# Layer 3 in quarters of the batch with VectorE transposing the scores, and the sequence loads, mask load and store in four parts

## The chip, the core and the metric

The kernel runs on one core of one Trainium2 chip. The core has TensorE (PE in the profile; PEld is its weight load), VectorE (DVE), ScalarE (ACT), GpSimd (POOL) and SyncE (SP). SP here only issues transfers; 16 DMA engines carry them out. The metric is the device time of one execution in microseconds (us).

## The reference

For a batch of 512, a sequence of 200 steps and 64 features, all in float32:

```python
tgt = concat([target broadcast over the steps, pos], -1) @ proj_w + proj_b     # 512 x 200 x 64
din = concat([tgt, seq, tgt - seq, tgt * seq], -1)                             # 512 x 200 x 256
h = sigmoid(din @ w1 + b1)                                                     # 80 units
h = sigmoid(h @ w2 + b2)                                                       # 40 units
score = (h @ w3 + b3)[..., 0]                                                  # 512 x 200
score = where(mask == 0, -1e9, score)
attn = softmax(score, axis=-1)
y = einsum('bs,bsd->bd', attn, seq)                                            # 512 x 64
```

Sigmoids are computed as tanh, with the halves and the shifts folded into weights and biases.

## The kernel before

**Two copies of the sequence.** The network needs the features on the partitions, the weighted sum at the end needs the batch on them. So the 26 MB sequence is read from device memory twice. The tiles `squares` get it in *groups* of 8 steps (25 groups, four transfers of 256 KB each, each transfer to one quarter of 32 partitions, in runs of 32 floats, that is 128 bytes). VectorE transposes them in blocks of 32 by 32 (L685, one instruction for a *quad* of 4 steps, two quads to a group). The tiles `seq_sb` get it in *blocks* of 16 steps (13 blocks, the last of 8), in natural layout: 128 partitions, each with 4 batch rows of 16 x 64 floats, that is 4 KB runs, one transfer of 2 MB for a block (L265, L272).

**One cycle of the main loop** handles a group. TensorE runs layer 1 for the first 64 units of a quad (L454, twice a cycle), layer 1 for the last 16 units of a group (L464, into the bank `pB`), layer 2 of the group before (L480, L487). VectorE transposes (L685), forms the products with the target (L692), and adds the target's part of layer 1 to what TensorE wrote (L822, L829). ScalarE does the tanh (L316, L354, L325). All operands are float32, and each matmul leaves two records in the trace.

**Every second cycle ends a block** of 16 steps. Layer 3 (`layer3`, L491) then turns the 8 saved tiles `G` (each 2 steps by 512 batch rows) into scores in `pB`: 8 matmuls of 512 columns over four column quarters of the array, so that each 32 rows of `pB` get the scores of a quarter of the steps. ScalarE copies them to SBUF with the bias b3 (`copy_rows`, L332), TensorE transposes them in four 128 x 128 pieces (`transpose_scores`, L508), and VectorE does the masked running softmax (`softmax_step`, L805 to L816) on 128 x 64. GpSimd multiplies a block of `seq_sb` with the exponentials and sums over its steps in a tree (L651 to L666). The last blocks are shared with VectorE and TensorE (L742 to L791, L529, L542). Layer 3 stands between the second L454 and L487 of its cycle; L464 behind it needs `pB` back from `copy_rows`.

**What sets the order.** Each engine has a list written out by hand and runs it in order; semaphores join the lists. SP has one list too: four `squares` transfers for each group and, after groups 5, 7, 9, ..., 23, one block of `seq_sb`. Then it waits, for the rings: a `squares` tile comes free when the group four before it is transposed (`s_x1`, L256), a `seq_sb` tile when GpSimd has multiplied the block two before (`s_mix`, L264, L268). At the start the first four quads have transfers of 128 KB, nine on SP, three on ACT, four on POOL (L253, L286, L288, L633). At the end one transfer stores the result (L275).

**Batch order.** `seq_sb`, the mask, the accumulators and the result have batch row q * 128 + p on partition p. `squares`, and so all of the network, have batch row r * 16 + k at column k * 32 + r (with j for k // 4 below). `copy_rows` permutes the columns on its way, since the two orders differ.

## Time and profile before

| what | value |
|---|---|
| time, median of 2 runs | 274.23 us (272.22 to 276.24) |
| the profiled execution's own time | 274.77 us |
| its span, first to last instruction | 273.0 us |
| TensorE busy | 261.1 us (96%) |
| VectorE busy | 224.6 us (82%) |
| GpSimd busy | 204.1 us (75%) |
| ScalarE busy | 157.4 us (58%) |
| queue 1 (SP's transfers) | 52.31 MB, 87.2% of 16 engines' span |
| granted TensorE clock | full in all 40 slices |

The busy shares are of the whole span. TensorE's is the highest, but its matmuls overlap and their ends are modelled, so that 96% does not say on its own that nothing else sets the time. "us to landing" is the time from the start of a transfer's issue to its last byte. The GB/s line cuts the asked stretch into 40 equal slices and gives what the DMA engines moved in each.

### The profile page before, as it was taken

What the parts mean: (1) busy time and instruction counts of PE and PEld (TensorE: products, weight loads), DVE (VectorE), ACT (ScalarE), POOL (GpSimd) and SP (SyncE); (2) the same over time, 40 slices, a digit from 0 to 9 for tenths busy, and PEclk for the clock granted to TensorE, in tenths of its full rate; (3) what the DMA queues carried; (4) which work ended last, traced back from release to release, by engine and by line L of the source; (5) the groups of instructions that cost most, each with busy time, mean ns of one, the idle gap of its engine ahead of it and who ended that gap; (6) DMA issues with size and microseconds to landing.
All of it is one profiled execution on the core that took longest, in us unless ns stands there. A gap on an engine that the chain in (4) does not pass through costs nothing.

```text
span 273.0 us, 5786 instructions
## 1 busy us (share of the span) xinstructions
PE 261.1 (96%) x2230; PEld 86.6 (32%) x2230; DVE 224.6 (82%) x317; ACT 157.4 (58%) x267; POOL 204.1 (75%) x142
## 2 busy tenths in 40 slices
PE   7997999999999999999999999999999899999884
PEld 4751323322332323223233223223323232232252
DVE  2869999698896986986996897979969769856794
ACT  2523764774765575567547738656855655677611
POOL 8750000199799799799897997996997997999470
PEclk9999999999999999999999999999999999999999
DMA  6999999999798999999999999999998999970401
GB/s 108 172 195 177 162 150 248 240 164 305 145 166 230 240 151 299 178 168 319 173 153 337 146 203 308 145 194 294 157 274 200 166 305 172 334 316 0 153 3 22
DMA packets 212515, 53.71 MB, mean 197 GB/s; under 512 B 205144, under 2 KB 205704, under 8 KB 212488
## 3 DMA queue, kind: packets, MB, share of 16 engines
q1 hardware_dynamic: 208112, 52.31, 87.2%
q10 hardware_dynamic: 3800, 0.48, 1.2%
q0 software_dynamic: 576, 0.56, 1.0%
q8 instruction: 18, 0.29, 0.4%
q14 instruction: 9, 0.07, 0.1%
HBM read 53.20 MB, written 0.13 MB: 195 GB/s over the span
## 4 chain that ended last, share of the span: by engine, by line
SPq 48%; PE 31%; DVE 8%; DMA 6%; issue 5%; ACT 1%; POOL 0%; DVEq 0%; POOLq 0%; ACTq 0%
SPq L243 44%; PE pA L454 9%; DMA squares<-in_L_rec_sequence_emb 6%; PE pB L464 5%; SPq L265 4%; PE pL L480 4%; PE pL L487 3%; DVE X L685 3%; PE pA L383 2%; PE pB L501 2%; DVE X L692 2%; PE pL L529 1%; DVE HidA L822 1%; PE pT L394 1%; ACT G L325 1%
## 5 line engine op out<-in xcount | busy, mean ns | idle before, releaser
L662 POOL TENSOR_TENSOR mix<-mix 128x520 f32<-128x520 f32 (+5 forms) x48 | 95.6, 1992 | 4.5
L316 ACT ACTIVATE HidA<-HidA,VA 128x512 f32<-128x512 f32 x100 | 67.0, 724 | 33.9 <-DVE HidA L822 33.9
L651 POOL TENSOR_TENSOR mix<-seq_sb,E 128x4096 f32<-128x4096 f32 (+2 forms) x12 | 76.2, 6348 | 5.2 <-ACT E L348 4.9
L325 ACT ACTIVATE G<-pL,bias 128x512 f32<-128x512 f32 x100 | 60.6, 688 | 28.8 <-PE pL L487 28.8
L692 DVE SCALAR_TENSOR_TENSOR X<-pT,P_pair,X 128x512 f32<-128x512 f32 x100 | 69.6, 737 | 0.2
L685 DVE STREAM_TRANSPOSE X<-squares 128x1024 f32<-128x1024 f32 x50 | 61.8, 1237 | 5.0 <-DMA squares<-in_L_rec_sequence_emb 4.9
L822 DVE TENSOR_TENSOR HidA<-pA,UA 128x1024 f32<-128x1024 f32 x50 | 59.6, 1192 | 5.3 <-PE pA L454 5.1
L454 PE MATMUL pA<-X,w_seq 64*64 64x512 f32 x400 | 53.6, 606 | 4.2 <-DVE HidA L822 4.1
L454 PE MATMUL pA<-X,w_sb 64*64 64x512 f32 x400 | 52.1, 589 | 0.0
L464 PE MATMUL pB<-X,wB 128*32 128x512 f32 x400 | 48.1, 598 | 0.0
L480 PE MATMUL pL<-HidA,w2A 64*64 64x512 f32 x400 | 47.5, 590 | 0.0
L829 DVE TENSOR_TENSOR HidB<-pB,UB 128x512 f32<-128x512 f32 x25 | 17.3, 691 | 26.3 <-PE pB L464 26.3
L649 POOL MEMSET masked<- 128x64 f32 x11 | 1.7, 151 | 49.2 <-ACT E L348 36.0
L487 PE MATMUL pL<-HidB,w2B 32*128 32x512 f32 x200 | 28.5, 640 | 0.0
L332 ACT ACTIVATE rows<-pB,bias 128x512 f32<-128x512 f32 x11 | 7.6, 687 | 29.3 <-PE pB L501 29.3
L454 PEld LDWEIGHTS pA<-X,w_sb 64*64 64x64 f32 x400 | 15.7, 133 | 27.2 <-issue 27.2
L480 PEld LDWEIGHTS pL<-HidA,w2A 64*64 64x64 f32 x400 | 15.1, 133 | 28.1 <-issue 23.8
L454 PEld LDWEIGHTS pA<-X,w_seq 64*64 64x64 f32 x400 | 11.7, 131 | 33.0 <-issue 22.7
L464 PEld LDWEIGHTS pB<-X,wB 128*32 128x32 f32 x400 | 10.4, 109 | 34.0 <-issue 25.7
L501 PE MATMUL pB<-G,w3s 128*32 128x512 f32 x176 | 21.2, 598 | 0.0
L354 ACT ACTIVATE HidB<-HidB,VB 128x512 f32<-128x512 f32 x25 | 18.2, 729 | 2.2 <-DVE HidB L829 2.2
L487 PEld LDWEIGHTS pL<-HidB,w2B 32*128 32x128 f32 x200 | 7.8, 182 | 20.6 <-issue 19.8
(130 smaller groups left out, 144.5 us busy)
## 6 DMA issues: line engine op xcount, KB each, us to landing
seq_sb<-in_L_rec_sequence_emb SPq DMA_DIRECT2D x12, 2048.0 KB, 9.9
squares<-in_L_rec_sequence_emb SPq DMA_DIRECT2D x92, 256.0 KB, 4.9
squares<-in_L_rec_sequence_emb SPq DMA_DIRECT2D x9, 128.0 KB, 3.7
seq_sb<-in_L_rec_sequence_emb SPq DMA_DIRECT2D x1, 1024.0 KB, 5.5
squares<-in_L_rec_sequence_emb POOLq DMA_DIRECT2D x4, 128.0 KB, 5.5
mask_i<-in_r_mask SPq DMA_DIRECT2D x1, 400.0 KB, 5.7
squares<-in_L_rec_sequence_emb ACTq DMA_DIRECT2D x3, 128.0 KB, 4.2
tgt_sb<-in_L_rec_target_emb SPq DMA_DIRECT2D x1, 128.0 KB, 2.3
```

What stands on the lines that cost most here:

```text
L243: queue.dma_start(squares[g % SQRING][j * TILE:(j + 1) * TILE, :, :, :], seq_sq[i, h, :, :, 4 * g:4 * g + 4, :]).then_inc(s_sq[g % SQRING] ...
L316: last = nc.scalar.activation(h, h, ACT.Tanh, scale=0.5, bias=VA[:, 4 * u + i:4 * u + i + 1])
L325: nc.scalar.activation(G[p % NG][:, :], pL2[p % 4][:, :], ACT.Tanh, scale=0.5, bias=bias2[:, 0:1])\
L454: last = nc.tensor.matmul(pA[k * HALF:(k + 1) * HALF, i * 512:(i + 1) * 512], w[half, :], x(2 * u + k)[half, :], start=(x is x1), stop=(x ...
L464: last = nc.tensor.matmul(pB[32 * j:32 * j + 32, :], wB_2d(n), x(4 * g + j), start=(n == 0), stop=(n == 1))
L480: nc.tensor.matmul(pL2[2 * k + r][i * HALF:(i + 1) * HALF, :], w2A[half, :], HidA[u % NZA][half, i, :], start=True, stop=False)
L487: last = nc.tensor.matmul(pL2[j][:, :], w2B[quarter, :, :].rearrange("k a m -> k (a m)"), HidB[g % NZB][quarter, :], start=False, stop=True)
L651: nc.gpsimd.tensor_tensor(mix[:, 0:k, 0:n, 0:D], seq_sb[c % RING][:, 0:k, 0:n, :], e[:, 0:k, 1:n + 1].unsqueeze(3).to_broadcast([P, k, n, ...
L662: nc.gpsimd.tensor_tensor(mix[:, 0:k, 0:n, :], mix[:, 0:k, 0:n, :], mix[:, 0:k, n:2 * n, :], ALU.add)\
L685: nc.vector.transpose(X1[g % 2][:, 2 * k:2 * k + 2, :], source).then_inc(s_x1, 1)
L692: nc.vector.scalar_tensor_tensor(out=X2[p % NX][:, :], in0=pT[:, :], scalar=P_pair[:, p:p + 1], in1=X1[p // 4 % 2][:, p % 4, :], op0=ALU.a ...
L822: nc.vector.tensor_tensor(HidA[u % NZA][:, :, :], pA[:, :].rearrange("p (i b) -> p i b", i=2), UA[:, :].unsqueeze(1).to_broadcast([P, 2, 5 ...
```

## The change

Layer 3 is rewritten, and the rest follows from it.

- **Layer 3.** Each of the 8 matmuls of 512 columns becomes four of 128 columns (32 for a block): column quarter j of the array gets the 128 batch columns of quarter j and all 8 tiles `G` in turn. So the scores land with 32 rows of steps by 128 batch columns for each quarter, in a bank of layer 2 (`pL2[0]`) and no longer in `pB`. It moves behind `layer1_last` of the same cycle.
- **Scores.** VectorE transposes the 128 x 128 of scores in 32 x 32 blocks, within the bank. `copy_rows` on ScalarE and `transpose_scores` on TensorE go, and with them the waits of TensorE on `s_rows`. The bias b3 is no longer added to the scores; what is preset for masked steps becomes -1e9 minus b3, which leaves the softmax as it is. GpSimd's preset is now an addition that reads `bias3` in place of a memset.
- **Batch order.** The transposed scores have batch row r * 16 + j * 4 + q on partition j * 32 + r. `seq_sb`, the mask and the result take this order. It is not one access pattern over 128 partitions, so each block of `seq_sb`, the mask and the store are four transfers of 32 partitions each. Runs in `seq_sb` stay 4 KB; the store's become 1 KB from 256 bytes, the mask's 3200 bytes from 800.
- **The first cycles.** Quad 3 is loaded by SP (two parts) and ACT (two parts, behind its setup) and no longer by POOL. On VectorE, the third L822 comes ahead of the products of quad 3, and in the second cycle quad 4's transposition and products move behind L829.

The diff, cut to its core:

```diff
-    PPT = BLK // 2 // NT
+    PPT = BLK // 2
...
-    seq_v = seq.rearrange("(q p) s d -> p q s d", p=P)
+    seq_v = seq.rearrange("(r j q) s d -> j r q s d", j=NT, q=Q)
...
         def bank3(c):
-            return {NBLK - 2: pA[:, 512:1024], NBLK - 1: pL2[0]}.get(c, pB)
-
-        def bank_st(c):
-            return {NBLK - 2: pA[:, 512:1024], NBLK - 1: pL2[1]}.get(c, pL2[0])
+            return pA[:, 512:1024] if c == NBLK - 2 else pL2[0]
...
-            for u, squares_of_it in ((0, 2), (1, 3), (2, 4)):
+            for u, squares_of_it in ((0, 2), (1, 3), (2, 4), (3, 2)):
...
+            def load_block(c):
+                n = steps_of(c)
+                for j in range(NT):
+                    sp.dma_start(seq_sb[c % RING][j * TILE:(j + 1) * TILE, :, 0:n, :],
+                                 seq_v[j, :, :, c * BLK:c * BLK + n, :]).then_inc(s_seq[c % RING], 16)
...
-                    sp.dma_start(mask_i[:, :, :], mask_v).then_inc(s_mask, 16)
+                    for j in range(NT):
+                        sp.dma_start(mask_i[j * TILE:(j + 1) * TILE, :, :], mask_v[j]).then_inc(s_mask, 16)
...
-                    sp.dma_start(seq_sb[c % RING][:, :, :, :], seq_v[:, :, c * BLK:(c + 1) * BLK, :])\
-                      .then_inc(s_seq[c % RING], 16)
+                    load_block(c)
...
             sp.wait_ge(s_fin, 2)
-            sp.dma_start(out_v, result[:, :, :]).then_inc(s_out, 16)
-            sp.wait_ge(s_out, 16)
+            for j in range(NT):
+                sp.dma_start(out_v[j], result[j * TILE:(j + 1) * TILE, :, :]).then_inc(s_out, 16)
+            sp.wait_ge(s_out, 16 * NT)
...
+            for j in range(2, 4):
+                load_first(act, 3, j)
...
-            def layer3(c, groups):
+            def layer3(c):
+
+                if c == NBLK - 2:
+                    pe.wait_ge(s_za, NQ)
                 if c < NBLK - 2:
-                    pe.wait_ge(s_zb, groups)
+                    pe.wait_ge(s_g, last_pair(c) + 2)
                 else:
-                    pe.wait_ge(s_za, NQ)
-                pe.wait_ge(s_g, last_pair(c) + 1)
-                per = pairs_of(c) // NT
-                for k in range(per):
+                    pe.wait_ge(s_g, last_pair(c) + 1)
+                for k in range(pairs_of(c)):
+                    p = c * BLK // 2 + k
+                    columns = G[p % NG][:, :]
                     for j in range(NT):
-                        p = c * BLK // 2 + j * per + k
-                        last = nc.tensor.matmul(bank3(c)[j * TILE:(j + 1) * TILE, :], w3s[:, k, :], G[p % NG][:, :],
-                                                start=(k == 0), stop=(k == per - 1))
+                        last = nc.tensor.matmul(bank3(c)[j * TILE:(j + 1) * TILE, 0:P],
+                                                w3s[:, k, :], columns[:, j * P:(j + 1) * P], start=(k == 0),
+                                                stop=(k == pairs_of(c) - 1))
                 last.then_inc(s_l3, 1)
...
                 if n < NGRP:
-                    if c is not None:
-                        pe.wait_ge(s_rows, c + 1)
                     layer1_last(n)
-                    if c is not None:
-                        pe.wait_ge(s_g, 4 * g + 1)
-                        transpose_scores(c)
-            layer3(NBLK - 2, NGRP)
-            layer3(NBLK - 1, NGRP)
-            transpose_scores(NBLK - 2)
-            transpose_scores(NBLK - 1)
+                c = block_of_last_group(n - L3_LAG)
+                if c is not None and n < NGRP:
+                    layer3(c)
+            layer3(NBLK - 2)
+            layer3(NBLK - 1)
...
+            def preset(r):
+
+                nc.gpsimd.tensor_scalar(masked[r][:, :, 1:BLK + 1], bias3[:, :].unsqueeze(2).to_broadcast([P, Q, BLK]),
+                                        NEG_INF, None, ALU.add).then_inc(s_fill, 1)
...
-                dve.wait_ge(s_st, c + 1)
+                dve.wait_ge(s_l3, c + 1)
+                nc.vector.transpose(bank3(c)[:, P:2 * P], bank3(c)[:, 0:P]).then_inc(s_soft, 1)
+                dve.wait_ge(s_soft, SOFT * c + 1)
                 dve.wait_ge(s_fill, c + 1)
```

**SP, from the fourth group on.** Names: `squares` the 32-partition tiles, `seq_sb` a block. Before:

```order
7 L243 DMA squares<-in_L_rec_sequence_emb 32x64x32 x12
8 L265 DMA seq_sb<-in_L_rec_sequence_emb 128x4x1024
9 L243 DMA squares<-in_L_rec_sequence_emb 32x64x32 x8
10 L265 DMA seq_sb<-in_L_rec_sequence_emb 128x4x1024
11 L243 DMA squares<-in_L_rec_sequence_emb 32x64x32 x8
```

With the change, at the same place:

```order
7 L237 DMA squares<-in_L_rec_sequence_emb 32x64x32 x12
8 L252 DMA seq_sb<-in_L_rec_sequence_emb 32x4x1024 x4
9 L237 DMA squares<-in_L_rec_sequence_emb 32x64x32 x8
10 L252 DMA seq_sb<-in_L_rec_sequence_emb 32x4x1024 x4
11 L237 DMA squares<-in_L_rec_sequence_emb 32x64x32 x8
```

The places in the queue are the same; each block is four transfers to 32 partitions where it was one to 128.

**PE, a cycle that ends a block and the start of the next.** Names: X the transposed steps and products, G the layer 2 outputs, wB and w2B weights for the last 16 units. Before:

```order
60 L501 MATMUL pB<-G,w3s 32x512 x8
61 L487 MATMUL pL<-HidB,w2B 128x512 x4
62 L464 MATMUL pB<-X_1,wB 32x512 x4
63 L464 MATMUL pB<-X_4,wB 32x512
64 L464 MATMUL pB<-X_5,wB 32x512
65 L464 MATMUL pB<-X_6,wB 32x512
66 L464 MATMUL pB<-X_7,wB 32x512
67 L508 MATMUL pL<-ident,rows 128x128 x4
68 L454 MATMUL pA<-X_0,w_seq 64x512 x4
```

With the change:

```order
60 L476 MATMUL pL<-HidB,w2B 128x512 x4
61 L453 MATMUL pB<-X_1,wB 32x512 x4
62 L453 MATMUL pB<-X_4,wB 32x512
63 L453 MATMUL pB<-X_5,wB 32x512
64 L453 MATMUL pB<-X_6,wB 32x512
65 L453 MATMUL pB<-X_7,wB 32x512
66 L492 MATMUL pL<-G,w3s 32x128 x32
67 L443 MATMUL pA<-X_0,w_seq 64x512 x4
```

Layer 3 takes the place of the score transposes, behind L464 (now L453), as 32 short matmuls.

**DVE, the next cycle.** With the change:

```order
60 L812 TENSOR_TENSOR HidB<-pB,UB 128x512
61 L785 STREAM_TRANSPOSE pL<-pL 128x128
62 L790 COPY_PREDICATED masked<-mask_i,pL 128x4x16
63 L793 TENSOR_REDUCE pL<-masked 128x4
64 L797 TENSOR_TENSOR shifted<-masked,pL 128x68
65 L799 COPY masked<-pL 128x4
66 L668 STREAM_TRANSPOSE X_1<-squares 128x1024
```

The small transposition L785 is new; it waits for layer 3, and the softmax and the next quad's transposition stand behind it in the queue.

## Rows read from the trace of the kernel before

**Rows 1.** The page: shares of the chain that ended last, by engine.
```profile
SPq 48%; PE 31%; DVE 8%; DMA 6%; issue 5%; ACT 1%; POOL 0%; DVEq 0%; POOLq 0%; ACTq 0%
```

**Rows 2.** What SP's queue waited for: us in total, times, longest us.
```profile
SPq L270 <- DVE mix_v L742: 19.3, 1, 19.3
...
SPq L243 <- DVE X L685: 2.2, 2, 1.3
```

**Rows 3.** SP's timeline, 75 to 219 us: start us, us, what it issued.
```profile
82.81 1.24 SPq L265 DMA_DIRECT2D seq_sb<-in_L_rec_sequence_emb  x1
...
217.66 1.66 SPq L265 DMA_DIRECT2D seq_sb<-in_L_rec_sequence_emb  x1
```

**Rows 4.** VectorE's timeline from 50 to 60 us, with the idle time before an instruction.
```profile
50.58 0.69 DVE L829 TENSOR_TENSOR HidB<-pB,UB 128x512 f32<-128x512 f32 x1 [2.10 <-PE pB L464]
...
59.40 0.69 DVE L829 TENSOR_TENSOR HidB<-pB,UB 128x512 f32<-128x512 f32 x1 [0.24 <-PE pB L464]
```

**Rows 5.** VectorE's timeline at 69.49 and 233.98 us.
```profile
69.49 0.69 DVE L829 TENSOR_TENSOR HidB<-pB,UB 128x512 f32<-128x512 f32 x1 [2.10 <-PE pB L464]
...
233.98 1.25 DVE L685 STREAM_TRANSPOSE X<-squares 128x1024 f32<-128x1024 f32 x1 [0.76 <-DMA squares<-in_L_rec_sequence_emb]
```

**Rows 6.** DMA rates, 80 to 100 us, 40 slices of 0.5 us; then 120 to 140 us.
```profile
GB/s 209 139 184 195 66 13 14 105 201 255 118 213 360 393 393 393 418 418 418 434 418 279 210 182 49 129 214 200 116 177 193 47 39 152 218 164 83 180 192 144
...
GB/s 168 133 193 225 136 149 168 61 133 115 352 410 426 418 418 434 426 410 410 320 212 204 102 144 187 186 150 192 155 154 196 149 142 167 177 116 180 194 86 14
```

**Rows 7.** DMA rates from 20 to 40 us, in slices of 0.5 us.
```profile
GB/s 140 158 197 172 25 27 108 293 361 238 218 154 143 208 157 93 190 195 125 162 198 162 160 202 92 178 216 164 119 204 180 147 190 127 157 188 191 46 14 140
```

**Rows 8.** SP's and POOL's timelines at the start.
```profile
2.68 9.03 SPq L238 DMA_DIRECT2D squares<-in_L_rec_sequence_emb  x9
11.75 7.97 SPq L243 DMA_DIRECT2D squares<-in_L_rec_sequence_emb  x4
19.77 2.51 SPq L260 DMA_DIRECT2D mask_i<-in_r_mask  x1
...
11.81 5.10 POOL L238 DMA_DIRECT2D squares<-in_L_rec_sequence_emb  x4 [0.30 <-POOL w3s L629]
```

**Rows 9.** TensorE's timeline, 237 to 244 us, in a cycle that ends a block.
```profile
238.36 1.93 PE L501 MATMUL pB<-G,w3s 128*32 128x512 f32 x16
...
243.14 0.66 PE L508 MATMUL pL<-ident,rows 128*128 128x128 f32 x4
243.72 0.66 PE L454 MATMUL pA<-X,w_seq 64*64 64x512 f32 x4
```

**Rows 10.** Short matmuls: 25 columns (chain in order of time), then 192 columns (timeline).
```profile
11.97 0.21 PE pL L415 x8
...
262.60 0.33 PE L529 MATMUL pL<-mix_v,ident 64*64 64x192 f32 x2
...
262.61 0.33 PE L529 MATMUL pT<-mix_v,ident 64*64 64x192 f32 x2
...
262.76 0.33 PE L529 MATMUL pL<-mix_v,ident 64*64 64x192 f32 x2
```

**Rows 11.** What POOL waited for, longest first.
```profile
POOL masked L649 <- DMA seq_sb<-in_L_rec_sequence_emb: 13.2, 9, 1.8
```

**Rows 12.** All engines, 257 to 265 us.
```profile
257.23 0.29 DVE L758 TENSOR_TENSOR acc<-acc,pT 128x130 f32<-128x130 f32 x1
...
259.53 0.23 DVE L805 COPY_PREDICATED masked<-mask_i,pA 128x64 f32<-128x64 int32 x1 [2.02 <-PE pA L508]
...
264.55 2.35 DVE L769 TENSOR_TENSOR mix_v<-seq_sb,pB 128x1024 f32<-128x1024 f32 x2
```

**Rows 13.** SP's timeline at the end: the last block's load and the store.
```profile
254.87 0.37 SPq L272 DMA_DIRECT2D seq_sb<-in_L_rec_sequence_emb  x1
270.58 0.39 SPq L275 DMA_DIRECT2D out_dram<-result  x1
```

**Rows 14.** The page, section 6, the last block's load: KB, us to landing.
```profile
seq_sb<-in_L_rec_sequence_emb SPq DMA_DIRECT2D x1, 1024.0 KB, 5.5
```

More of the change, by code:

```diff
@@ L126, in din_attention_program @@
         G = [sb(f"G{r}", [P, 512]) for r in range(NG)]
-        rows = [sb(f"rows{r}", [P, 512]) for r in range(2)]
+        crossed_sb = [sb(f"crossed_sb{r}", [P, Q * D]) for r in range(2)]
         masked = [sb(f"masked{r}", [P, Q, BLK + 1]) for r in range(2)]
@@ L326, in second_layer @@
                   .then_inc(s_g, 1)
[L328 to L334 removed]
             def exponentials(c):
[L337 removed]
+                act.wait_ge(s_soft, SOFT * c + 4)
                 w = steps_of(c) + 1
@@ L360, in _ @@
                     first_units(2 * n)
-                c = block_of_last_group(n - L3_LAG)
-                if c is not None and c < NBLK - 2:
-                    copy_rows(c)
                 if 0 <= g < NGRP:
@@ L375, in _ @@
                 act.wait_ge(s_crossed, c - SHARED)
-                nc.scalar.activation(rows[c % 2][:, 0:k * D], crossed[c][:, 0:k * D], ACT.Copy).then_inc(s_back, 1)
+                nc.scalar.activation(crossed_sb[c % 2][:, 0:k * D], crossed[c][:, 0:k * D], ACT.Copy).then_inc(s_back, 1)
         @block.tensor
@@ L489, in layer2_last @@
                 last.then_inc(s_l2, 1)
-            def layer3(c, groups):
+            def layer3(c):
+                if c == NBLK - 2:
+                    pe.wait_ge(s_za, NQ)
                 if c < NBLK - 2:
-                    pe.wait_ge(s_zb, groups)
+                    pe.wait_ge(s_g, last_pair(c) + 2)
                 else:
-                    pe.wait_ge(s_za, NQ)
-                pe.wait_ge(s_g, last_pair(c) + 1)
-                per = pairs_of(c) // NT
-                for k in range(per):
+                    pe.wait_ge(s_g, last_pair(c) + 1)
+                for k in range(pairs_of(c)):
+                    p = c * BLK // 2 + k
+                    columns = G[p % NG][:, :]
                     for j in range(NT):
-                        p = c * BLK // 2 + j * per + k
-                        last = nc.tensor.matmul(bank3(c)[j * TILE:(j + 1) * TILE, :], w3s[:, k, :], G[p % NG][:, :],
-                                                start=(k == 0), stop=(k == per - 1))
+                        last = nc.tensor.matmul(bank3(c)[j * TILE:(j + 1) * TILE, 0:P],
+                                                w3s[:, k, :], columns[:, j * P:(j + 1) * P], start=(k == 0),
+                                                stop=(k == pairs_of(c) - 1))
                 last.then_inc(s_l3, 1)
-            def transpose_scores(c):
-                pe.wait_ge(s_rows, c + 1)
-                for q in range(Q):
-                    last = nc.tensor.transpose(bank_st(c)[:, q * P:(q + 1) * P], rows[c % 2][:, q * P:(q + 1) * P],
-                                               ident[:, :])
-                last.then_inc(s_st, 1)
             setup_targets()
@@ L541, in bring_back @@
                     there = slice((1 - h) * HALF, (2 - h) * HALF)
-                    last = nc.tensor.matmul(sums[c][there, 0:k * D], ident[half, half], rows[c % 2][half, 0:k * D],
+                    last = nc.tensor.matmul(sums[c][there, 0:k * D], ident[half, half], crossed_sb[c % 2][half, 0:k * D],
                                             start=False, stop=True)
@@ L567, in _ @@
                     layer1_first(2 * n + 1)
-                c = block_of_last_group(n - L3_LAG)
-                if c is not None and n < NGRP:
-                    layer3(c, n)
                 if 0 <= g < NGRP and n != NGRP - 1:
@@ L631, in _ @@
             pool.wait_ge(s_set, W3_SET)
-            for j in range(4):
-                load_first(pool, 3, j)
+            def preset(r):
+                nc.gpsimd.tensor_scalar(masked[r][:, :, 1:BLK + 1], bias3[:, :].unsqueeze(2).to_broadcast([P, Q, BLK]),
+                                        NEG_INF, None, ALU.add).then_inc(s_fill, 1)
+            pool.wait_ge(s_vset, BIAS_SET)
             for r in range(2):
-                nc.gpsimd.memset(masked[r][:, :, 1:BLK + 1], NEG_INF).then_inc(s_fill, 1)
+                preset(r)
             nc.gpsimd.memset(acc[:, :, :], 0.0).then_inc(s_tree, 1)
@@ L648, in _ @@
                 if c + 2 < NBLK:
-                    nc.gpsimd.memset(masked[c % 2][:, :, 1:BLK + 1], NEG_INF).then_inc(s_fill, 1)
+                    preset(c % 2)
                 k = KEPT.get(c, Q)
@@ L832, in _ @@
             targets_first(0)
-            for n in range(NGRP):
-                if 0 <= n - 1 < NGRP:
+            transpose_quad(2)
+            products(2)
+            targets_first(1)
+            transpose_quad(3)
+            layer2_weights()
+            targets_first(2)
+            products(3)
+            targets_last(0)
+            for n in range(1, NGRP):
+                if n > 1:
                     targets_last(n - 1)
```

59 lines of the change are left out of this document (18 added, 41 removed).

## Prediction

> **What bounds the kernel now.** I read the page, then what SP's queue waited for, then the two timelines whose periods can be compared, then the DMA rates. TensorE's 96% suggests that it is the bound. The chain that ended last says otherwise: SP's queue holds 48% of the span, TensorE 31% [rows 1]. And SP hardly ever waits for a free tile: for `squares` 2.2 us in two waits, and the 19.3 us are one wait at the end, after the stream is over [rows 2]. So from 3 to 230 us SP issues one transfer behind the other, as fast as the DMA side takes them.
>
> The periods of two cycles show how near the two limits are. SP's issues of a `seq_sb` block at 82.81 and 217.66 are seven periods apart: (217.66 - 82.81) / 7 = 19.26 us [rows 3]. Where nothing is late, the compute engines take 18.91 us: L829 at 50.58 and at 69.49 [rows 4, 5]. So the transfers are the slower by 0.35 us a period, the lead of the first groups is eaten up, and at the end VectorE waits for the data (0.76 us at 233.98) [rows 5]. **What is added to the stream of transfers is added to the time; what is taken from TensorE is mostly not taken from it.**
>
> Inside a period the rates have two levels [rows 6]. While a block of `seq_sb` flows, slice after slice stands at 360 to 434 GB/s; while `squares` alone flow, the peaks are 209 to 218 and the mean is lower (the slices above 218 touch a block). A block is 2048 KB, 2.1 MB; at the mean of the full slices, about 405 GB/s, it takes 5.2 us (86 to 91 us, and again 125 to 130 us).
>
> **The change part by part.**
>
> *The blocks of `seq_sb` in four parts, the term that decides.* Bytes and 4 KB runs stay; what changes is that a part goes to 32 partitions. No row of before has long runs to 32 partitions, so the bounds are the two levels. If the run length makes the level, a block still takes 5.2 us: no cost. If the 32 partitions make it, a block flows at the 218 GB/s at which `squares` peak: 2.1 MB / 218 = 9.6 us, 4.4 us more. Which row is nearer? `squares` differ from `seq_sb` in both things. But their ceiling is half of the other level (218 against 405 to 434), which is what half of the ways into the memory would give, while a cost per run would fall there only by accident. And the mask, in runs of 800 bytes to 128 partitions, went at 293 and 361 GB/s between slower slices [rows 7]: a run a fifth as long hardly costs there. I take the upper end, 4.4 us. Ten blocks are issued ahead of the last `squares` (82.81 is the third of them, 217.66 the tenth), so the last `squares` come 10 x 4.4 = **44 us later**.
>
> The Trainium skill has a rule for this place (SBUF — State Buffer, "Door 1: The DMA port swizzle"): 32 partitions of a quarter reach only 8 of the memory's 16 DMA ports, and a transfer to partitions 0 to 31 measured 189 GB/s where one to all 128 measured 328; two transfers to two halves are said to run one after the other. The trace neither shows nor contradicts this, since its only 32-partition transfers have short runs. By the rule a block costs what I took, about 44 us over the stream; by the run-length reading nothing.
>
> Two smaller effects of the parts pull opposite ways. Between transfers of `squares` the rate dips (under 150 in every third or fourth slice), by eye some 0.3 us each, three more dips a block: up to +0.9. Around a block the engines starve (13 and 14 GB/s at 82.5 us, 49 at 92 us [rows 6]), and an earlier first part could fill that: up to -1.5. I take 0 and keep -15 to +9 us for the range.
>
> *The place of the first quads, the mask.* SP gets two more of its 128 KB transfers: 9.03 / 9 = 1.0 us each, +2. POOL's four no longer run beside SP's first group, which took 7.97 us for four [rows 8], against (19.26 - 5.2) / 2 = 7.0 for four later: -1. ScalarE's two parts come in their place, half of that: +0.5. The mask took SP 2.51 us in one; in four I take the same. Sum **+1.5 us**. The new order of VectorE's first cycles lets TensorE start its third quad earlier, but the next data still come when SP's stream brings them: 0, since the waits for the stream cover it. If they did not, it would be worth about one instruction of 1.2 us.
>
> *TensorE.* The four score transposes go: L508 starts at 243.14 and L454 behind it at 243.72, so 0.58 us a block [rows 9]. Layer 3 streams the same columns (8 x 512 against 32 x 128), but in 64 records. The bounds: 8 records of 25 columns took 0.21 us, 26 ns each, so 64 x 26 = 1.7 us; a transpose of 128 columns on the whole array takes 0.58 / 4 = 145 ns with its weight load, on four column quarters side by side 36 ns, so 2.3 us. With 192 columns, four records start every 0.16 us, 40 ns each [rows 10]; in proportion to the columns 128 give 27, and with a little for the weights 30 ns: 1.9 us, as L501 now (1.9). So TensorE gains some 0.5 us a block, 12 or 13 times, about 6 us in all, of which in the stretch that the transfers bound nothing arrives. The cover is the wait for `squares`; without it, see the rivals.
>
> *VectorE.* One transposition of 128 x 128 a block: an eighth of the columns of L685 (1.25 [rows 5]) is 0.15 us, and a short instruction here takes 0.23 (L805 [rows 12]); I take 0.25 us. More important is the wait that it adds: it needs layer 3, which now ends 1.9 us after L464, while L829 ahead of it ends 0.7 us after L464. VectorE stands for 1.2 us, with the softmax and the next quads' work queued behind it. But it stood for 2.10 us ahead of L829 in the same place before [rows 5], as layer 3 was then ahead of L464; that idle moves and shrinks. In the softmax cycle VectorE had 0.24 us of slack [rows 4]; 0.25 for the transposition and 0.58 less on TensorE leave about nothing. Hidden while the transfers bound, late by a few tenths a block if they don't.
>
> *ScalarE and GpSimd.* ScalarE loses 13 copies of 0.7 us; at 58% busy that is worth nothing until the tail. GpSimd's preset costs perhaps 0.2 us more, inside the 1.5 us it waits for each block (13.2 us in nine [rows 11]).
>
> *The tail after the last `squares`.* One block's transposes fall in it, -0.5. Before, the softmax of block 11 started at 259.53, behind copy and transposes; now it can start when layer 3 is done (255.14 + 1.9, as the page's L501 there) and VectorE is free (257.23 + 0.29 = 257.52), with the transposition at 257.8: **-1.7 us** [rows 12]. The last load (1024 KB) is issued at 254.87 and took 5.5 us [rows 13, 14]; at half rate it takes 2.2 us more and four issues of 0.4 us, so it lands near 263.5, or 263.0 with the 0.5 taken off. L769 needs it at 264.55 - 2.2 = 262.3: +0.7. The store in four issues of 0.39 us: +1.2 [rows 13]. Sum **-0.3 us**.
>
> **Sum**, against the profiled execution's own 274.8 us (0.5 above the median of 274.2): 274.8 + 44 + 1.5 - 0.3 = 320.0, that is **319.5 us** against the median.
>
> **The rivals.**
>
> *A: the parts run at 218 GB/s (the forecast), 319.5 us.* With the two smaller effects 304 to 330. For it: the ceiling at half. Chance 0.67.
>
> *B: the parts overlap in part*, since engines that are ahead write another quarter than those behind. At some 300 GB/s a block takes 7.0 us, 1.8 more: 274.2 + 18 + 1.5 - 0.5 = 293 us, between 284 and 304. For it: right behind the mask a slice stands at 238 [rows 7], so two transfers can share the engines for a moment. Chance 0.12.
>
> *C: the run length made the level; the blocks cost what they did.* The transfers still bound at 19.26 us, TensorE's gain vanishes behind them: 274.2 + 1.5 - 1.0 (the tail without half rate) = 275 us, 270 to 280. For it: nothing excludes it but the half. Chance 0.10.
>
> *D: as C, and the starving around a block goes, because its first part starts flowing while the others are issued.* It decides once the stream's period falls by more than 0.9 us, below TensorE's new 18.4 (18.91 - 0.5). Then ten periods gain 19.26 - 18.4 each, 8.6 us: 274.7 - 8.6 = 266 us, faster by 3%, 260 to 268. For it: 1.5 us of nearly no transfers a period [rows 6]. Against: C's premise, and more. Chance 0.11.
>
> **The numbers.** Predicted 319.5 us. From 284 to 330 us lie A but for a little and B, 0.78; the forecast's own range is 304 to 330. A measurement of this kernel tells 2% (5.5 us) from no change. Faster by over 2%: D, 0.11. Within 2%: C, 0.09. Slower: A, B and the upper end of C, 0.80.
>
> **What the profile after would show.** Right: while a block flows, slices at 200 to 220 GB/s and none near 400; a period of SP's blocks of 23 to 24 us in place of 19.26; VectorE waiting 3 to 5 us a period for `squares` ahead of its large transposition; TensorE busy for under 85% of the span. Layer 3's 64 records in 1.7 to 2.3 us with L454 right behind. Wrong: slices at 400 in the four-part loads (C or D; then the period tells which of the two). TensorE's granted clock was full in every slice; now it would stand idle for several us in each period. If the clock then fell, the work behind each gap would take longer, and it would cost only what is more than the 23.7 - 18.4 = 5.3 us of room in a period.

## The result, and the profile after

The changed kernel takes **316.58 us** (median of 11 runs, 314.99 to 319.88), the kernel before 277.22 us (10 runs, 272.22 to 280.03; the two of the table above are among them): ratio **1.1525**, 95% interval 1.1436 to 1.1614. The ratio of the two medians is 1.142. Forecast A gave 319.5 us with a range of its own of 304 to 330. Ratios here and below leave out runs that the chip disturbed for either kernel; medians are of all runs.

The page of the changed kernel, sections 1, 2, 3, 4 and 6:

```profile
PE 267.1 (85%) x2778; PEld 99.9 (32%) x2778; DVE 230.8 (73%) x330; ACT 149.8 (48%) x254; POOL 201.9 (64%) x138
...
PEclk9999999979979979989989989989999968999998
...
q1 hardware_dynamic: 210144, 52.57, 92.7%
...
SPq 82%; PE 6%; DMA 5%; issue 3%; DVE 3%; ACT 0%; DVEq 0%
...
seq_sb<-in_L_rec_sequence_emb SPq DMA_DIRECT2D x48, 512.0 KB, 8.9
```

SP's queue held 48% of the chain that ended last [rows 1]; now it holds 82%. Queue 1 moved 52.57 MB, before 52.31: the 0.26 MB more are the two 128 KB transfers of quad 3 that POOL issued before; the rest is the same. TensorE is no longer at full clock throughout (the 6s, 7s and 8s in PEclk).

What the engines waited for, in us, times, longest:

```profile
POOL masked L613 <- DMA seq_sb<-in_L_rec_sequence_emb: 85.1, 10, 35.8
...
DVE X L668 <- DMA squares<-in_L_rec_sequence_emb: 40.0, 14, 5.3
PE pA L443 <- DVE HidA L805: 37.1, 15, 5.0
...
DVE HidB L812 <- PE pB L453: 9.8, 23, 1.3
```

VectorE stands for `squares` (L668, L685 before) for 40.0 us, and TensorE stands behind VectorE for 37.1. GpSimd's wait for blocks was 13.2 us before [rows 11]. The wait ahead of L812 shrank, as the step on VectorE said (2.10 us each time before [rows 4, 5]).

DMA rates, 80 to 100 us, 40 slices of 0.5 us, against the first line of [rows 6]:

```profile
GB/s 185 176 169 53 12 56 164 218 146 113 156 184 184 193 159 162 192 151 69 175 216 167 158 202 152 134 202 131 20 108 188 336 262 229 197 197 229 197 197 229
```

No slice of a block stands near 400. The block starts at about 95.5 us with one slice of 336 and goes on at 197 to 262. In slices of the same width from 40 to 260 us the highest is 352.

SP's timeline of the changed kernel (start us, us, what it issued), then three rows of the kernel before that did not stand ahead of the prediction:

```profile
2.67 12.23 SPq L232 DMA_DIRECT2D squares<-in_L_rec_sequence_emb  x11
14.94 6.55 SPq L237 DMA_DIRECT2D squares<-in_L_rec_sequence_emb  x4
21.53 3.03 SPq L262 DMA_DIRECT2D mask_i<-in_r_mask  x4
24.61 19.60 SPq L237 DMA_DIRECT2D squares<-in_L_rec_sequence_emb  x12
44.24 2.83 SPq L252 DMA_DIRECT2D seq_sb<-in_L_rec_sequence_emb  x4
...
91.53 3.80 SPq L252 DMA_DIRECT2D seq_sb<-in_L_rec_sequence_emb  x4
...
256.63 2.81 SPq L252 DMA_DIRECT2D seq_sb<-in_L_rec_sequence_emb  x4
...
273.04 25.24 SPq L252 DMA_DIRECT2D seq_sb<-in_L_rec_sequence_emb  x12
310.87 1.73 SPq L275 DMA_DIRECT2D out_dram<-result  x4
```

```profile
22.32 19.35 SPq L243 DMA_DIRECT2D squares<-in_L_rec_sequence_emb  x12
41.71 1.60 SPq L265 DMA_DIRECT2D seq_sb<-in_L_rec_sequence_emb  x1
...
230.56 24.68 SPq L272 DMA_DIRECT2D seq_sb<-in_L_rec_sequence_emb  x3
```

These cut the extra time in three. To the first block: 44.24 - 41.71 = +2.5 us. Over ten blocks, to the end of the last `squares`: (273.04 - 44.24) - (230.56 - 41.71) = 228.8 - 188.85 = **+40.0 us**. Behind that: (314.2 - 273.04) - (273.0 - 230.56) = -1.3 us. Together 41.2, the difference of the spans.

### The profile page after: what moved, and what is told of

Read it like the earlier page. It is cut to its first block, busy times and chain, and to the rows that moved or that the text cites. A ratio compares the mean times of both kernels' runs of the same rounds, so it can differ in the third digit from the quotient of the medians.

```text
span 314.2 us, 6883 instructions
## 1 busy us (share of the span) xinstructions
PE 267.1 (85%) x2778; PEld 99.9 (32%) x2778; DVE 230.8 (73%) x330; ACT 149.8 (48%) x254; POOL 201.9 (64%) x138
## 3 DMA queue, kind: packets, MB, share of 16 engines
q1 hardware_dynamic: 210144, 52.57, 92.7%
## 4 chain that ended last, share of the span: by engine, by line
SPq 82%; PE 6%; DMA 5%; issue 3%; DVE 3%; ACT 0%; DVEq 0%
SPq L237 66%; SPq L252 10%; SPq L232 4%; DMA squares<-in_L_rec_sequence_emb 3%; DMA seq_sb<-in_L_rec_sequence_emb 2%; PE pA L443 2%; PE pB L453 1%; PE pL L514 1%; SPq L262 1%; PE pL L476 1%; DVE mix_v L726 1%; PE pL L492 1%; PE pL L469 1%; DVE X L675 0%; DVE HidA L805 0%
## 5 line engine op out<-in xcount | busy, mean ns | idle before, releaser
L645 POOL TENSOR_TENSOR mix<-mix 128x520 f32<-128x520 f32 (+5 forms) x48 | 95.5, 1989 | 4.5
L443 PE MATMUL pA<-X,w_seq 64*64 64x512 f32 x400 | 59.0, 659 | 38.8 <-DVE HidA L805 37.1
L668 DVE STREAM_TRANSPOSE X<-squares 128x1024 f32<-128x1024 f32 x50 | 61.9, 1237 | 40.0 <-DMA squares<-in_L_rec_sequence_emb 40.0
L613 POOL TENSOR_SCALAR masked<-bias 128x64 f32<-128x64 f32 x13 | 4.8, 370 | 94.9 <-DMA seq_sb<-in_L_rec_sequence_emb 85.1
L443 PE MATMUL pA<-X,w_sb 64*64 64x512 f32 x400 | 59.1, 656 | 0.0
L453 PE MATMUL pB<-X,wB 128*32 128x512 f32 x400 | 48.1, 598 | 0.0
L443 PEld LDWEIGHTS pA<-X,w_seq 64*64 64x64 f32 x400 | 11.6, 137 | 72.4 <-issue 61.2
L476 PE MATMUL pL<-HidB,w2B 32*128 32x512 f32 x200 | 31.6, 706 | 0.0
L443 PEld LDWEIGHTS pA<-X,w_sb 64*64 64x64 f32 x400 | 18.1, 145 | 29.4 <-issue 29.4
L812 DVE TENSOR_TENSOR HidB<-pB,UB 128x512 f32<-128x512 f32 x25 | 17.3, 691 | 9.8 <-PE pB L453 9.8
L492 PEld LDWEIGHTS pL<-G,w3s 128*32 128x32 f32 x736 | 20.5, 110 | 7.5 <-issue 6.6
L492 PE MATMUL pL<-G,w3s 128*32 128x128 f32 x736 | 22.3, 273 | 0.7 <-ACT G L327 0.7
L453 PEld LDWEIGHTS pB<-X,wB 128*32 128x32 f32 x400 | 10.4, 109 | 36.3 <-issue 36.3
L476 PEld LDWEIGHTS pL<-HidB,w2B 32*128 32x128 f32 x200 | 8.7, 203 | 25.9 <-issue 24.3
```

The costliest lines, as they stand in the source:

```text
L443: last = nc.tensor.matmul(pA[k * HALF:(k + 1) * HALF, i * 512:(i + 1) * 512], w[half, :], x(2 * u + k)[half, :], start=(x is x1), stop=(x ...
L453: last = nc.tensor.matmul(pB[32 * j:32 * j + 32, :], wB_2d(n), x(4 * g + j), start=(n == 0), stop=(n == 1))
L492: last = nc.tensor.matmul(bank3(c)[j * TILE:(j + 1) * TILE, 0:P], w3s[:, k, :], columns[:, j * P:(j + 1) * P], start=(k == 0), stop=(k == ...
L645: nc.gpsimd.tensor_tensor(mix[:, 0:k, 0:n, :], mix[:, 0:k, 0:n, :], mix[:, 0:k, n:2 * n, :], ALU.add)\
L668: nc.vector.transpose(X1[g % 2][:, 2 * k:2 * k + 2, :], source).then_inc(s_x1, 1)
```

## The experiments

Theory A: all of it is the blocks' transfers, because 32 partitions of a quarter take the DMA engines twice as long a byte. Rivals: the number of transfers costs, or narrow transfers as such, or another part of the change.

**The four parts alone, in the kernel before.**

```diff
-sp.dma_start(seq_sb[c % RING][:, :, 0:n, :], seq_v[:, :, c * BLK:c * BLK + n, :])
+for j in range(NT):
+    part = slice(j * TILE, (j + 1) * TILE)
+    sp.dma_start(seq_sb[c % RING][part, :, 0:n, :], seq_v[part, :, c * BLK:c * BLK + n, :])
```

> The kernel before, with each block of seq_sb loaded in four transfers of 32 partitions, batch order and all else as before. Theory 1 (32 partitions halve the rate of a transfer, and the transfers bound the kernel): blocks flow at 200 to 220 GB/s, 4.4 us more for each of ten, SP's period 23.6 us, time 274 + 44 = 318 us (ratio 1.14 to 1.17). Theory 2 (layer 3's new place, VectorE's wait for it and the reordered cycles cost the time, the loads are innocent): 274 to 280 us, blocks at 400 GB/s.

315.56 us, ratio 1.1371 (1.133 to 1.1412), a little under the 1.14 to 1.17 expected. Nothing else of the change is in this kernel, and it is within about 1 us of the changed kernel. So the parts suffice.

**Four parts of 128 partitions**, one batch quarter `q` each: as many transfers, the same bytes and runs.

```diff
+for q in range(Q):
+    sp.dma_start(seq_sb[c % RING][:, q, 0:n, :], seq_v[:, q, c * BLK:c * BLK + n, :])
```

> The kernel before, with each block of seq_sb loaded in four transfers of 512 KB that each go to all 128 partitions (one batch quarter q each). As many transfers as in the changed kernel, but each wide. Theory 1 (the width of the destination decides): 400 GB/s, 272 to 280 us. Rival (the number of transfers decides, each with its own start and end): as e1_parts32, about 318 us.

275.99 us, ratio 0.9974 (0.9936 to 1.0011). Four transfers in place of one cost nothing.

**Two parts of 64 neighbouring partitions.**

> The kernel before, with each block of seq_sb loaded in two transfers of 64 partitions (0 to 63, 64 to 127). Rate in proportion to the partitions, up to all of it at 64 (32 gave about 214 GB/s in the changed kernel, so 64 would give 400): 274 to 278 us. Half of the ways into the memory for any transfer within one half of the partitions: 214 GB/s as with 32, 312 to 318 us. The Trainium skill (SBUF - State Buffer, Door 1: The DMA port swizzle) expects the second, since partitions 0 to 63 reach the same 8 ports as 0 to 31.

315.69 us, ratio 1.1365 (1.1299 to 1.1431): as slow as 32. DMA rates from 80 to 100 us, of the kernels with parts of 32, of 128 and of 64 partitions in this order:

```profile
GB/s 103 206 182 144 170 222 87 188 212 78 14 45 197 217 134 134 195 149 140 172 195 170 196 235 124 262 311 221 205 229 180 238 188 213 270 246 221 197 238 188
```

```profile
GB/s 124 168 157 84 166 195 172 34 63 190 216 180 173 311 393 287 410 418 418 410 410 418 353 265 214 108 55 176 203 152 141 184 182 47 161 195 126 14 86 195
```

```profile
GB/s 89 205 209 131 142 194 108 146 212 143 17 21 128 217 196 131 170 207 180 185 159 180 178 122 92 111 238 319 238 221 221 188 238 180 221 246 238 188 238 188
```

In the first and third line the block begins with one high slice (311, 319) and goes on at 180 to 270; in the second it stands at 410 to 418.

**Is it the number of partitions, or which ones?** The first experiment with part j on every fourth partition.

```diff
-    part = slice(j * TILE, (j + 1) * TILE)
+    part = slice(j, 128, NT)
```

> The first experiment (315.6 us: the kernel before, each block in four transfers of 32 partitions, in runs of 4 KB) with one change: part j covers partitions j, j+4, j+8, ..., j+124 in place of 32 neighbours. Number of partitions, bytes, run length, number and order of the transfers stay the same. Theory 'count': a transfer to fewer than 128 partitions runs at 214 GB/s whatever partitions they are; the slices of the blocks read 180 to 250 GB/s and the time is 312 to 319 us. Theory 'place': the rate belongs to which partitions are written at the same time, and 32 spread over all 128 go as fast as all 128; the slices read 380 to 430 GB/s and the time is 275 to 280 us, as in the second experiment. In between: 32 spread partitions reach the paths of all but fewer of each, slices near 300, time near 295. I give 'place' 0.6, 'count' 0.3.

283.85 us, ratio 1.0366 (1.0322 to 1.041). Its DMA rates, 120 to 140 us:

```profile
GB/s 185 184 136 159 189 146 197 192 180 184 170 63 13 117 229 311 385 393 352 287 197 295 328 385 386 324 259 194 115 89 66 132 213 186 129 153 203 161 172 176
```

Still 32 partitions a transfer, yet slices of 385 to 393. Which partitions are written decides, not how many; 'place' holds, though the time is a little above its 275 to 280, and the slices dip between 197 and 295 in the middle of a block. That rest, about 1.3 us a period ((226.49 - 82.50) / 7 = 20.57 by SP's timeline, against 19.26), I did not take apart.

**Do two quarters of different halves help each other?** First the order 0, 2, 1, 3 in one queue.

> The first experiment (315.6 us) with the order of the four transfers of a block changed from partitions 0-31, 32-63, 64-95, 96-127 to 0-31, 64-95, 32-63, 96-127, all from SP. If neighbours in one queue run after one another, the order does nothing: slices at 180 to 250 GB/s and 314 to 317 us. If they overlap in part and only neighbours in the same half get in each other's way, the slices rise to 280 and more and the time falls to 285 to 305 us. I expect the first, 0.8.

315.77 us, ratio 1.1219 (1.1141 to 1.1298) in a session where the kernel before took 281.29: in us as the first experiment. Then parts 2 and 3 from ScalarE's queue.

> The kernel before with each block in four transfers of 32 partitions, as in the first experiment (315.6 us), but parts 2 and 3 (partitions 64 to 127) of every block except the last are issued by ScalarE, in its own queue, while SP issues parts 0 and 1. It tells whether the low rate belongs to the partitions that one moment's transfers cover, or to one queue. Theory 'set': transfers that cover partitions 0-63 and 64-127 at the same time use the destination paths of all 128 and add up; where the two queues' parts lie side by side the slices read 350 to 430 GB/s, and the time comes to 276 to 290 us, depending on how well they line up. Theory 'limit': about 214 GB/s is the most that transfers narrower than 128 partitions get together, whatever set they cover; the slices stay at 190 to 250 and the time at 308 to 318 us. I give 'set' 0.5.

326.85 us, ratio 1.1566 (1.1464 to 1.1667), slower than either theory. The two halves hardly met: SP issued its parts at 90.14, ScalarE's own list let it issue only at 96.01, and its parts then ran beside `squares`. The queues' share of the 16 engines' time from 122 to 126 us (packets, MB, share), and the rate over 100 to 120 us (last column):

```profile
q10 hardware_dynamic: 174, 0.65, 77.5%
q1 hardware_dynamic: 1555, 0.20, 42.0%
```

```profile
100.00:120.00 20.00, 16.68 (x136) 4.57 (x132) 14.17 (x17) 8.06 (x14) 13.57 (x7) 0.91 1.00 176
```

With both queues at work the engines are full and move 0.85 MB in 4 us, 213 GB/s. In this stretch parts and `squares` side by side do not add. Whether two halves of the same block would, stays open; this run did not test it.

**The rest of the change without the narrow transfers.** The old batch order and the wide loads and store stay; ScalarE writes `G` permuted, and layer 3 reads the columns of each quarter with a stride.

```diff
-nc.scalar.activation(G[p % NG][:, :], pL2[p % 4][:, :], ACT.Tanh, ...)
+nc.scalar.activation(G[p % NG][:, :].rearrange("u (r k) -> u r k", k=SQ),
+                     pL2[p % 4][:, :].rearrange("u (k r) -> u r k", r=TILE), ACT.Tanh, ...)
...
-columns = G[p % NG][:, :]
+columns = G[p % NG][:, :].rearrange("u (q j r) -> u j q r", j=NT, r=TILE)
```

> The changed kernel with the wide loads back: ScalarE writes G in batch order (the permuting read that copy_rows had, 0.69 us as without), layer 3's matmul for quarter j reads four runs of 32 columns, so that the transposed scores stand in the old batch order, and each block, the mask and the result are one transfer again. If the transfers bound as before (period 19.26 us) the gain of layer 3 stays hidden but for the tail: 271 to 274 us (ratio 0.98 to 0.99). If an earlier start of layer 3's successors also fills the stream's gaps: 264 to 268 (0.96 to 0.97). If the broken reads slow layer 3 (over 2.3 us for its 64 records) or the permuting tanh is slower than 0.69 us: 275 or more.

278.1 us, ratio 1.0004 (0.9965 to 1.0043). The permuting tanh takes 688 ns as before and layer 3 1.86 us, but my 271 to 274 us was wrong: this kernel is bound by the stream of transfers too, and in its trace the stream is slower. SP's blocks at 81.20 and 222.89 are (222.89 - 81.20) / 7 = 20.24 us apart. Three of the seven periods make the difference (22.48, 21.13 and 20.59 us; the others are 19.01 to 19.85). Its DMA rates, 80 to 100 us:

```profile
GB/s 203 149 144 203 162 198 171 171 149 229 369 401 426 377 410 401 418 426 369 241 204 107 29 25 25 25 17 14 38 183 213 175 150 206 122 12 81 202 199 143
```

Behind the block the engines run nearly dry for some 3.5 us, before for under 1 us at 92 us [rows 6]. In these 20 us the longest issue of a `squares` transfer held SP for 9.8 us, in the kernel before for 6.9. Such a long period is not this version's alone: the kernel before has one too, 22.07 us from its block at 60.74, with 8 to 15 GB/s for 2 us from 70.5 on. Whether the three long periods belong to the version or to the execution that was traced is not shown: the kernel before, run alongside, took 277.16 us, as long as this version, while its trace is of an execution of 274.77.

**The compute alone.** Only the first two blocks are loaded; the later ones' work reads what these left, so the weighted sums are not the reference's. First the kernel before, then the version above.

```diff
-sp.dma_start(seq_sb[c % RING]..., seq_v...)      # every block
+if c < RING: sp.dma_start(seq_sb[c % RING]..., seq_v...)
```

> The kernel before, with only the first two blocks of seq_sb loaded; the later ones use what lies in the two tiles, so the weighted sums are of the wrong steps. It takes 11 of 13 blocks out of the stream of transfers and leaves all compute. If the stream bounds the kernel before (theory): VectorE no longer waits for squares, the period of L829 is 18.91 us throughout, time some 5 us less than before, 268 to 271 (ratio 0.97 to 0.98). If compute bounds it: 274 (ratio 1.00).

274.09 us, ratio 0.9798 (0.9729 to 0.9866), its period 18.91 us throughout. The ratio is the expected one, the time is not: 268 to 271 us were expected, and 274 stood there for the rival. The kernel before took 279.25 us when run alongside; at another time it took 273.6 us (13 runs), as much as this one. So the 2% are not a fixed price of the stream. The two traces give it without this drift. The first and the last L829 of the kernel before, then of this one:

```profile
24.22 0.68 DVE L829 TENSOR_TENSOR HidB<-pB,UB 128x512 f32<-128x512 f32 x1
...
252.26 0.69 DVE L829 TENSOR_TENSOR HidB<-pB,UB 128x512 f32<-128x512 f32 x1 [0.63 <-PE pB L464]
```

```profile
27.10 0.68 DVE L829 TENSOR_TENSOR HidB<-pB,UB 128x512 f32<-128x512 f32 x1
...
251.56 0.69 DVE L829 TENSOR_TENSOR HidB<-pB,UB 128x512 f32<-128x512 f32 x1 [0.63 <-PE pB L464]
```

That is 228.04 us against 224.46: in the execution that was traced the stream costs the kernel before 3.6 us. The loads left out come after the first L829, so that its 2.9 us later start is a difference of executions and not of the edit.

> The same omission in e4_merged, which has the new layer 3 and the wide loads. In e4_merged two cycles took 18.53 us where nothing was late, against 18.91 before. If the gain of layer 3 is real and only hidden by the stream: 12 x 0.38 + 1.7 in the tail = 6 us below e5_before_light, 262 to 266 (ratio to before 0.95 to 0.96). If the new waits take the gain back: equal to e5_before_light.

268.31 us, ratio 0.9594 (0.9513 to 0.9675); period 18.53 us but for one of 19.65. In time it is above the expected 262 to 266, as the one before it was; the 6 us between the two came out as 5.8. So what the change takes from the engines is worth 5.8 us, once no transfer is late: 0.38 us a period and the rest at the ends.

**The changed kernel with the same loads left out.**

> The changed kernel with only the first two blocks of the sequence loaded; the later blocks' work reads what these left (the output of those parts is not the reference's). Theory 'blocks': all that the change costs is the blocks' transfers in parts. Then SP has time, the cycles take the pace of the compute, and the time is that of the merged version with the same loads left out, 268.3 us, plus 0.5 to 2 us for the first loads, the mask and the store in parts: 268 to 272 us, below the kernel before with the same loads left out (274.1). Rival: some of the 39 us is elsewhere (the squares' order, the quarter-wise work of VectorE, GpSimd's presets, the cycle order); then it stays above 276 us. I give 'blocks' 0.85.

274.05 us, ratio 1.0042 (1.0003 to 1.008), above my 268 to 272, though still below 276. VectorE's timeline of this kernel, then of the version above with the same loads:

```profile
43.99 0.69 DVE L812 TENSOR_TENSOR HidB<-pB,UB 128x512 f32<-128x512 f32 x1 [0.20 <-PE pB L453]
...
81.05 0.69 DVE L812 TENSOR_TENSOR HidB<-pB,UB 128x512 f32<-128x512 f32 x1 [0.20 <-PE pB L453]
...
85.93 1.25 DVE L668 STREAM_TRANSPOSE X<-squares 128x1024 f32<-128x1024 f32 x1 [4.19 <-DMA squares<-in_L_rec_sequence_emb]
...
95.01 0.69 DVE L812 TENSOR_TENSOR HidB<-pB,UB 128x512 f32<-128x512 f32 x1 [1.05 <-PE pB L453]
...
105.30 0.69 DVE L812 TENSOR_TENSOR HidB<-pB,UB 128x512 f32<-128x512 f32 x1 [0.20 <-PE pB L453]
```

```profile
42.46 0.69 DVE L811 TENSOR_TENSOR HidB<-pB,UB 128x512 f32<-128x512 f32 x1 [0.87 <-PE pB L452]
...
79.52 0.69 DVE L811 TENSOR_TENSOR HidB<-pB,UB 128x512 f32<-128x512 f32 x1 [0.20 <-PE pB L452]
88.88 0.69 DVE L811 TENSOR_TENSOR HidB<-pB,UB 128x512 f32<-128x512 f32 x1 [0.20 <-PE pB L452]
```

The spans differ by 7.0 us: 1.5 at the start (43.99 against 42.46); 4.6 in one cycle, where the second block, loaded in parts, makes `squares` late (81.05 to 95.01 is 13.96 us, 79.52 to 88.88 is 9.36); 0.9 for the store in four. All other cycles have the same period. The 1.5 us at the start are no price of the change: in the trace of the full changed kernel, whose list is the same up to there, the same L812 stands at 40.20, ahead of both. I had left the price of the two blocks that stay out of this expectation. Eleven blocks fewer bring 314.2 - 273.7 = 40.5 us; under the rival most of the 39 us would have stayed.

**Can the stream be made faster?** In the version above, ScalarE issues the third and fourth `squares` transfer of each later group, in a second queue; then the same in the kernel before.

```diff
+if n + 3 < NGRP:                       # ScalarE, end of cycle n
+    if n + 3 >= SQRING: act.wait_ge(s_x1, 2 * (n + 3 - SQRING) + 2)
+    for j in range(2, 4): load_squares(act, n + 3, j)
```

> e4_merged with the squares of the upper half of the partitions (j = 2, 3) issued by ScalarE from group 3 on, at the end of its cycle, and those of the lower half by SP: two queues that write different halves at once. Theory 1a (each half of the partitions has its own limit of some 218 GB/s): slices of squares alone rise over 250 GB/s, the stream no longer bounds the kernel, 264 to 269 us (ratio 0.96 to 0.975). Theory 1b (128 byte runs hold squares at 218 GB/s wherever they go): ceiling stays 218; then only the gaps behind a block may fill, 268 to 275. Against both: issuing takes ScalarE 2 x 1.5 us a cycle and delays its tanh, over 278 us.

270.6 us, ratio **0.9549** (0.9453 to 0.9646): **this version beats both kernels**. Its four runs lie apart (266.7, 267.36, 273.83, 273.98 us). The ratio goes by the first two; by the medians it is 270.6 / 279.25 = 0.969. The trace is of the 273.83 us.

> The same split in the kernel before. Theory 1a: 266 to 270 us (compute bound, as e5_before_light). Theory 1b: 270 to 275. ScalarE late: over 278 us.

277.48 us, ratio 0.9826 (0.9725 to 0.9927), by the medians 0.994; in time it is above the 270 to 275 of theory 1b. DMA rates of the kernel before with two queues, 80 to 100 us, and what SP waited for in the faster of the two versions:

```profile
GB/s 216 217 216 229 198 173 199 209 176 213 158 131 204 175 21 135 123 328 426 393 434 369 369 418 426 410 373 216 217 217 218 214 217 218 232 238 136 121 188 204
```

```profile
SPq L237 <- DVE X L672: 53.6, 16, 5.8
SPq L251 <- POOL mix L638: 52.2, 10, 17.9
```

`squares` still stop at 214 to 218 (single slices read up to 238), now flat where they were ragged, and no dry stretch follows the block (the 216 and 217 right behind 373). So theory 1b holds for the rates. SP now waits for free tiles for over 100 us (2.2 us for `squares` before [rows 2]): the stream is ahead, and the compute sets the time. With one queue the better compute gave nothing (1.0004); with two it gives about 2.8% over the kernel before with two (0.9549 against 0.9826; by the medians 2.5%). No run of the one reaches into those of the other (up to 273.98, from 274.17), so the sign is safe; with four runs each the size is rough.

## Why the prediction was right, point by point

- **The total: closer than the sum deserves.** The 319.5 us are 2.9 us off the measured median. But the sum added 45.2 us to the kernel before, and between the traces it is 41.2 us, between the medians 39.4. The 277.22 us of the kernel before, 3.0 above the 274.2 that the sum started from, hides the rest; that is luck.
- **The bound** was the stream of transfers, as said, but by little: 19.26 us a period against 18.91. Leaving transfers out takes 3.6 us off the main loop in the traces; taking work from the engines alone brings nothing.
- **The blocks, 44 us: right in mechanism, 10% too large.** Over ten blocks it is +40.0. The seven middle periods of [rows 3] grew from 19.26 to (256.63 - 91.53) / 7 = 23.59 us, 4.33 each against 4.4 taken; the first two grew by 6.2 together, since before had one period of 22.07 us (60.74 to 82.81 in SP's timeline) that the sum didn't look at, and the tenth block, behind which only one group follows, added 3.5. The choice between the two bounds rested on "half" and on the mask's 800-byte runs, and held: runs of 4 KB to 32 and 64 neighbours gave 180 to 270 GB/s (mean about 217 in the full slices shown, with one higher slice at the start of a block), the same runs to 128 over 400. The rule of the Trainium skill that was weighed (SBUF — State Buffer, "Door 1: The DMA port swizzle") agrees in two points: 64 neighbours were no faster than 32, and 32 spread over all partitions nearly reached the wide rate. The figures that the prediction took from it, 189 and 328 GB/s, are for 1 MiB and lower than the 217 and 405 here; the limits that the same table gives beside them, about 218 and 436 GB/s, fit better. No run here shows the ports themselves.
- **The two smaller effects, taken as 0.** They do not show apart; 4.33 against 4.4 leaves them -0.1 a period.
- **Start, +1.5: it was +2.5 between these two traces.** Eleven 128 KB transfers took 12.23 us against 9.03 for nine (+3.2, forecast +2), the group behind them 6.55 against 7.97 (-1.4, forecast -1 and +0.5 for ScalarE's two parts), the mask in four 3.03 against 2.51 (+0.5, forecast 0) [rows 8], and the next twelve +0.25. One pair of traces does not settle a term of this size: the changed kernel with few loads, the same up to there, issues its first block at 42.51 in place of 44.24, and the traces of the kernels that start as before does issue theirs at 41.37 to 43.78.
- **TensorE.** Layer 3's 64 records, in TensorE's timeline of the changed kernel:

```profile
138.05 1.86 PE L443 MATMUL pA<-X,w_seq 64*64 64x512 f32 x8 [3.18 <-DVE HidA L805]
...
144.38 1.93 PE L492 MATMUL pL<-G,w3s 128*32 128x128 f32 x64
146.24 1.09 PE L443 MATMUL pA<-X,w_seq 64*64 64x512 f32 x8
```

  From 144.38 to 146.24 they take 1.86 us; forecast 1.9. The gain a period is 0.38 (18.91 to 18.53), forecast 0.5, and it is hidden as forecast.
- **VectorE.** Its timeline in the same cycle, and in the tail:

```profile
135.54 1.25 DVE L668 STREAM_TRANSPOSE X<-squares 128x1024 f32<-128x1024 f32 x1 [3.52 <-DMA squares<-in_L_rec_sequence_emb]
...
146.38 0.33 DVE L785 STREAM_TRANSPOSE pL<-pL 128x128 f32<-128x128 f32 x1 [1.05 <-PE pL L492]
...
298.89 0.29 DVE L742 TENSOR_TENSOR acc<-acc,pT 128x130 f32<-128x130 f32 x1
299.10 0.32 DVE L785 STREAM_TRANSPOSE pA<-pA 128x128 f32<-128x128 f32 x1
299.45 0.24 DVE L790 COPY_PREDICATED masked<-mask_i,pA 128x64 f32<-128x64 int32 x1
...
302.17 0.32 DVE L785 STREAM_TRANSPOSE pL<-pL 128x128 f32<-128x128 f32 x1
```

  The new wait is 1.05 us, forecast 1.2; the transposition 0.33, forecast 0.25. The wait of 3 to 5 us a period for `squares` is there (3.52). With 0.08 us more for the transposition, "about nothing" of slack may have been a little short, which may be part of the 0.12 us by which the period gained less; that isn't taken apart.
- **Tail, -0.3: it was -1.3.** The softmax of block 11 starts 299.45 - 298.89 = 0.56 us behind the start of L742, before 259.53 - 257.23 = 2.30 behind L758 [rows 12]: -1.7, to the tenth. The way from SP's issue at 273.04 to L742 is 25.85 us, before 230.56 to 257.23, 26.67: -0.8, forecast -0.5. The +0.7 for the last load did not come: it landed in time. The second small transposition (302.17) stood in no term, and from L790 to L857 the tail is 0.4 longer. The store adds 0.9 us, forecast 1.2: from its issue at 310.87 to the end it is 3.3 us, before 2.4 [rows 13]. Sum -1.2, from the rounded terms.
- **The signs.** All came but one at the edge: TensorE was busy for 85% of the span, where under 85% was named.
- **The rivals.** C and D fall with the slices, B with them, the time, and the order 0, 2, 1, 3, which changed nothing. D's second half was not empty, though: where a second queue filled the dry stretches the kernel became faster; parts filled none.
- **The clock.** It fell to half behind the gaps, as the last paragraph allowed: eight L443 records took 1.86 us at 138.05, just behind a gap, and 1.09 at 146.24. Between, one row by stages (the number behind the engines' is the granted clock):

```profile
139.00:140.00 1.00, 1.00 (x11) 0.40 (x7) 1.00 (x2) 0.27 (x1) 1.00 (x1) 0.50 0.74 117
```

  That is the lower of the two levels, 1.2 GHz; from 142 us on it is full again. It costs nothing while a period has room: VectorE still stands 40.0 us for `squares` in all.

## What to carry to other kernels

Before splitting a transfer, look at which partitions each piece writes, and price it by the slices in which that kind of piece flows; pieces of a batch quarter over all 128 partitions were free here, pieces to 32 or 64 neighbours cost twice the time. A busiest engine at 96% was not the bound: the periods of two queues, and what SP waits for, said so, and an experiment with the loads left out puts a number on it. Compare such a pair within one session, or by stages of their traces. Here the stream bound, its rate had dry stretches behind a large transfer, and a second queue filled them; only then was the compute that was saved worth anything.

## What the runs showed of the hardware that I had not expected

- A ceiling of 214 to 218 GB/s for the 128-byte runs to 32 partitions holds with two queues too (single slices up to 238); what the second queue fills is only the dips and the dry stretch behind a block.
- The issue of one small transfer behind a 2 MB one can hold SP for 6.9 to 9.8 us, and the engines then run dry for up to 3.5 us.
- A gap is dearer than its length: in the changed kernel with few loads VectorE waited 4.19 us for data in one cycle and the cycle lost 13.96 - 8.24 = 5.7 us (8.24 is the undisturbed cycle, 62.51 to 70.75). The other 1.5 us are waits for TensorE (0.67, and 1.05 in place of 0.20), in a stretch of 20 us whose mean granted clock was 0.91.
- The kernel before, which stands at the edge of the transfers, took 273.6 to 281.3 us by session (medians), while a kernel with neighbours in parts did not follow: 315.56 us where the kernel before took 277.16, and 315.77, with only the order of the parts changed, where it took 281.29. What differs between the sessions is not known; a ratio to the kernel before holds for its session only.
